# TensorE forms the last batch's weighed rows and residual in PSUM by diagonal products; VectorE alone adds those of the other batches

**Profile.** One profiled execution on the slowest core, in us unless ns is written; L12 is line 12 of the kernel. 1 busy time (PEld: TensorE's weight loads), 2 busy tenths in 40 slices (PEclk: granted clock), 3 DMA queues, 4 the chain that ended last, 5 costly groups with the idle time before them and its releaser, 6 DMA issues.

```text
span 257.8 us, 5011 instructions
## 1 busy us (share of the span) xinstructions
PE 227.3 (88%) x1416; PEld 193.5 (75%) x1416; DVE 149.8 (58%) x512; ACT 122.1 (47%) x314; POOL 148.3 (58%) x169
## 2 busy tenths in 40 slices
PE   7999899899989999999984999999999999980740
PEld 2478798697879797889973988888888877880740
DVE  2853462458556959489633556666666513548991
ACT  2273604922661632841702566666666635444450
POOL 0062584998889888555780166666555641435750
PEclk9999999999999999999997799999999999999595
DMA  5944057231441120224523255555545208523134
GB/s 171 373 147 104 0 170 241 83 81 42 123 124 44 62 83 21 85 82 144 184 88 98 66 163 163 149 150 154 155 141 160 88 0 286 207 80 81 63 111 154
DMA packets 21579, 31.72 MB, mean 123 GB/s; under 512 B 3248, under 2 KB 14257, under 8 KB 21556
## 3 DMA queue, kind: packets, MB, share of 16 engines
q1 hardware_dynamic: 17552, 22.46, 28.4%
q0 software_dynamic: 3456, 8.43, 9.5%
q10 hardware_dynamic: 548, 0.53, 0.6%
HBM read 19.70 MB, written 12.76 MB: 126 GB/s over the span
## 4 chain that ended last, share of the span: by engine, by line
PE 52%; DVE 17%; DMA 8%; issue 8%; POOL 7%; ACT 5%; SPq 1%; POOLq 0%; ACTq 0%; DVEq 0%
PE bank L329 14%; PE bank L330 11%; PE bank L331 11%; PE bank L588 4%; POOL x_slots L1319 4%; PE bank L371 3%; DMA xt_raw<-in_xT 3%; DMA x_slots<-x,slot 2%; DVE x L1214 2%; DVE stat_end L1227 2%; PE bank L609 2%; DVE xt_raw L1032 2%; PE bank L385 2%; DMA k_sb<-y_pairs 2%; DVE top_i L1012 1%
## 5 line engine op out<-in xcount | busy, mean ns | idle before, releaser
L1363 POOL DMA_INDIRECT y_pairs<-x_t,dst x40 | 38.9, 973 | 36.3 <-DVE dst L1172 29.8
L329 PE MATMUL bank<-wf_hi,ot_hi 128*128 x120 | 42.4, 353 | 1.1 <-issue 0.6
L1319 POOL DMA_INDIRECT x_slots<-x,slot x32 | 32.3, 1008 | 14.5 <-issue 8.3
L330 PE MATMUL bank<-wf_lo,ot_hi 128*128 x120 | 34.7, 289 | 0.0
L331 PE MATMUL bank<-wf_hi,ot_lo 128*128 x120 | 34.6, 288 | 0.0
L329 PEld LDWEIGHTS bank<-wf_hi,ot_hi 128*128 128x128 f32 x120 | 23.5, 196 | 7.9 <-issue 6.5
L329 PE MATMUL bank<-x1t_hi,wf_hi 128*128 128x512 f32 x64 | 26.2, 410 | 1.8 <-DVE xt_raw L1032 1.8
L331 PE MATMUL bank<-x1t_hi,wf_lo 128*128 128x512 f32 x64 | 25.3, 395 | 0.0
L330 PE MATMUL bank<-x1t_lo,wf_hi 128*128 128x512 f32 x64 | 25.2, 394 | 0.0
L1300 POOL TENSOR_TENSOR wf_lo<-stage,wf_hi 128x512 fp32r<-128x512 f32 x18 | 23.2, 1289 | 1.4
L330 PEld LDWEIGHTS bank<-wf_lo,ot_hi 128*128 128x128 f32 x120 | 23.8, 198 | 0.0
(11 more groups left out here) (178 smaller groups left out, 628.0 us busy)
## 6 DMA issues: line engine op xcount, KB each, us to landing
o_sb<-x_slots SPq DMA_DIRECT2D x40, 129.0 KB, 2.1
stage<-in_wffn SPq DMA_DIRECT2D x18, 256.0 KB, 2.7
x<-in_x SPq DMA_DIRECT2D x4, 512.0 KB, 7.4
out<-x SPq DMA_DIRECT2D x8, 256.0 KB, 2.5
xt_raw<-in_xT SPq DMA_DIRECT2D x3, 512.0 KB, 6.6
x_slots<-fill SPq DMA_DIRECT2D x9, 129.0 KB, 2.7
x<-in_watt SPq DMA_DIRECT2D x4, 256.0 KB, 6.0
k_sb<-y_pairs SPq DMA_DIRECT2D x2, 512.0 KB, 4.0
```

What stands on the lines that cost most here:

```text
L329: mm(o, w_hi, m_hi, start=start, stop=False, **more)
L330: mm(o, w_hi, m_lo, start=False, stop=False, **more)
L1319: pool.indirect_dma_start(out=x_scat, out_offset=bass.IndirectOffsetOnAxis(ap=slot[:, j, t:t + 1], axis=0), in_=x1[:, t, :], in_offset=Non ...
L1363: pool.indirect_dma_start(out=y_scat, out_offset=bass.IndirectOffsetOnAxis(ap=dst[:, j:j + 1], axis=0), in_=ey[:, u, :], in_offset=None, b ...
```

**Timings so far.**

| | before |
|---|---|
| median of 3 runs | 261.2 us (259.9 to 261.29) |
| time of the profiled execution | 259.67 us |
| its span | 257.8 us |
| mean granted TensorE clock | 0.961 |
| busy: PE / DVE / ACT / POOL | 227.3 / 149.8 / 122.1 / 148.3 us |
| chain that ended last, whole span | PE 52%, DVE 17%, DMA 8%, issue 8%, POOL 7%, ACT 5% |

**Computes.**

```python
x = layernorm(x + attention(x))                      # 4 batches x 512 tokens x 256
topk_w, topk_ids = top_k(softmax(x @ w_gate), 2)     # 8 experts, two for each token
topk_w = topk_w / sum(topk_w)
routed = sum over j of topk_w[j] * expert[topk_ids[j]](x)      # the weighed rows
shared = (silu(x @ Wg) * (x @ Wu)) @ w_sh_down
x = layernorm(x + routed + shared)                   # x on the right is the residual
```

**Change tried.** TensorE now starts batch 3's sums: before the products of `shared_dn(3, ...)` it adds, for each tile, the two rows of the pair through a diagonal matrix of their weights and the residual through the identity, all in plain float32, into the same PSUM bank. VectorE builds the eight 128x128 diagonals after `shared_lo(2, 1)`, ahead of the experts, in the tile `stage`, which therefore is no longer a home of a pair (five homes instead of six). VectorE's `combine` takes pairs 0 to 5; pairs 6 and 7 and `shared_out(3, ...)` are gone from it, and the moments and the norm of batch 3 read PSUM. ScalarE's weighing and GpSimd's adding are gone. VectorE's order after the experts is new.

```diff
...
         b_raw = k_sb[:, 0:3, :].rearrange("p a d -> p (a d)")
         fill = sb("fill", [P, DT])
+        diag = stage[:, :, :].rearrange("p a (t n) -> p (a t) n", n=P).rearrange("p (t j) n -> p t j n", j=TOPK)
         sg, hf = xt_raw[:, 0], xt_raw[:, 1]
         hh_hi = xt_hi[:, :, :, :].rearrange("p a k n -> p (a k) n")
...
         free = [homes(k_sb[:, :, :].rearrange("p t d -> p (t d)")),
                 homes(v_sb[:, :, :, :].rearrange("p t k n -> p (t k n)")[:, 0:TB * D]),
-                homes(stage[:, :, :].rearrange("p a n -> p (a n)")),
                 homes(x1_t[:, :, :].rearrange("p k n -> p (k n)")),
                 homes(q_t[:, :, :].rearrange("p k n -> p (k n)")),
                 homes(o_sb[:, :, :].rearrange("p t d -> p (t d)")[:, 0:TB * D])]
...
                 sp.wait_ge(ey_st[u], 16 * (NT // RING))
             for n in range(T // UNIT):
                 if n >= n_pair:
-                    sp.wait_ge(S["add_out"], n - n_pair + 1)
+                    sp.wait_ge(S["acc_out"], UNIT * (n - n_pair + 1))
                 rows = slice(2 * n * UNIT * P, 2 * (n + 1) * UNIT * P)
                 sp.dma_start(pair[n].rearrange("p i j d -> p i (j d)"),
                              y_scat[rows, :].rearrange("(i p j) d -> p i (j d)", p=P, j=TOPK)).then_inc(pair_in[n], 16)
...
                 if part != 0:
                     last.then_inc(S["sgu_mm"], 1)
+            def last_rows(o, t):
+
+                i = T - TB + t
+                pe.wait_ge(pair_in[i // UNIT], 16)
+                for j in range(TOPK):
+                    mm(o, diag[:, t, j, :], pair[i // UNIT][:, i % UNIT, j, :], start=(j == 0), stop=False)
+                mm(o, ident, x1[:, i, 0:D], start=False, stop=False)
+
             def shared_dn(b, h):
                 pe.wait_ge(S["shh_out"], CS * (b + 1))
...
                 m_hi, m_lo = hh(b)
                 for t in (2 * h, 2 * h + 1):
                     o = sum_bank(b, h)[:, (t % 2) * D:(t % 2 + 1) * D]
+                    if b == NB - 1:
+                        last_rows(o, t)
                     for c in range(CS):
                         w = slice(SH_DN + c * D, SH_DN + (c + 1) * D)
                         n = slice(t * P, (t + 1) * P)
                         last = split3(o, m_hi[:, c, n], m_lo[:, c, n], wf_hi[:, w], wf_lo[:, w],
-                                      c == 0, c == CS - 1)
+                                      c == 0 and b < NB - 1, c == CS - 1)
                 last.then_inc(S["sdn_mm"], 1)
...
             for c in range(CS - 1):
                 shared_gu(3, c)
             pe.wait_ge(S["ey_out"], NT)
+            pe.wait_ge(S["diag_out"], TB * TOPK)
             shared_dn(2, 0)
             shared_gu(3, CS - 1)
             shared_dn(2, 1)
...
                 activation(r, r, ACT.Identity, scale=nw[:, b, 1, t:t + 1], bias=nw[:, b, 3, t:t + 1]
                            ).then_inc(S["fin_out"], 1)
-            def weigh(n):
-
-                act.wait_ge(pair_in[n], 16)
-                act.wait_ge(S["wtop_out"], 1)
-                for i in range(n * UNIT, (n + 1) * UNIT):
-                    for j in range(TOPK):
-                        y = pair[n][:, i % UNIT, j, :]
-                        activation(y, y, ACT.Identity, scale=w_top[:, j, i:i + 1]).then_inc(S["wy_out"], 1)
-
-            shared_sg(2, 2)
-            shared_hh(2, 2)
-            shared_sg(2, 3)
-            shared_hh(2, 3)
-            weigh(0)
-            shared_sg(3, 0)
-            shared_hh(3, 0)
-            weigh(1)
-            shared_sg(3, 1)
-            shared_hh(3, 1)
-            weigh(2)
-            shared_sg(3, 2)
-            shared_hh(3, 2)
-            weigh(3)
-            shared_sg(3, 3)
-            shared_hh(3, 3)
+            for b, c in [(2, c) for c in range(AHEAD, CS)] + [(3, c) for c in range(CS)]:
+                shared_sg(b, c)
+                shared_hh(b, c)
             for b in range(NB - 1):
                 for t in range(TB):
                     apply_norm(b, t)
...
                 if h == 0:
                     dve.wait_ge(S[f"scattered{b}"], 16 * TOPK * TB)
                 if b >= EARLY_B:
-                    dve.wait_ge(S["acc_out"], (b - EARLY_B) * TB + 2 * h + 2)
+                    dve.wait_ge(S["acc_out"], b * TB + 2 * h + 2)
                 v.tensor_tensor(r, sum_bank(b, h)[:, :].rearrange("p (i d) -> p i d", i=2), r, ALU.add
                                 ).then_inc(S["sres_out"], 1)
...
             shared_out(1, 1)
             shared_h(2, 1)
             shared_lo(2, 1)
+            dve.wait_ge(S["wf_split"], 2 * NCH)
+            for t in range(TB):
+                for j in range(TOPK):
+                    i = T - TB + t
+                    v.tensor_scalar(diag[:, t, j, :], ident, w_top[:, j, i:i + 1], None, ALU.mult
+                                    ).then_inc(S["diag_out"], 1)
             def e_x_lo(j, u):
                 dve.wait_ge(S["xe_hi_out"], j + 1)
...
                     if j:
                         link(ins)
+            def last_sum(t):
+                return sum_bank(NB - 1, t // 2)[:, (t % 2) * D:(t % 2 + 1) * D]
+
             def last_moments(b, ts):
                 for t in ts:
+                    r = x1[:, b * TB + t, 0:D]
                     if b < EARLY_B:
-                        dve.wait_ge(S["add_out"], (b * TB + t) // UNIT + 1)
+                        dve.wait_ge(S["acc_out"], b * TB + t + 1)
+                    elif b < NB - 1:
+                        dve.wait_ge(S["sres_out"], 2 * b + t // 2 + 1)
                     else:
-                        dve.wait_ge(S["sres_out"], 2 * b + t // 2 + 1)
-                    last = v.bn_stats(stat_end[:, b, t, :], x1[:, b * TB + t, 0:D])
+                        dve.wait_ge(S["sdn_mm"], 2 * b + t // 2 + 1)
+                        r = last_sum(t)
+                    last = v.bn_stats(stat_end[:, b, t, :], r)
                 link(last)
                 for t in ts:
                     v.bn_aggr(mv[:, b, t, :], stat_end[:, b, t, :]).then_inc(S["bn_out"], 1)
             def apply_norm(b, t):
                 dve.wait_ge(S["ln_last_out"], t // 2 + 1)
-                r = x1[:, b * TB + t, 0:D]
-                v.tensor_scalar(r, r, mv[:, b, t, 0:1], nw[:, b, 1, t:t + 1], ALU.subtract, ALU.mult
-                                ).then_inc(S["fin_last_out"], 1)
+                v.tensor_scalar(x1[:, b * TB + t, 0:D], last_sum(t), mv[:, b, t, 0:1], nw[:, b, 1, t:t + 1],
+                                ALU.subtract, ALU.mult).then_inc(S["fin_last_out"], 1)
             def h_and_lo(b, c):
                 shared_h(b, c)
...
             for c in range(AHEAD, CS):
                 h_and_lo(2, c)
-            h_and_lo(3, 0)
+            shared_h(3, 0)
+            combine(0)
+            shared_lo(3, 0)
+            combine(1)
+            shared_h(3, 1)
+            combine(2)
+            shared_lo(3, 1)
+            last_moments(0, range(TB))
+            shared_h(3, 2)
+            combine(3)
+            shared_lo(3, 2)
             combine(4)
-            h_and_lo(3, 1)
-            last_moments(0, range(TB))
-            h_and_lo(3, 2)
+            shared_h(3, 3)
             combine(5)
+            shared_lo(3, 3)
+            last_moments(1, range(TB))
             shared_out(2, 0)
-            h_and_lo(3, 3)
-            last_moments(1, range(TB))
-            combine(6)
             shared_out(2, 1)
-            combine(7)
             last_moments(2, range(TB))
             for h in range(TB // 2):
-                shared_out(3, h)
                 last_moments(3, range(2 * h, 2 * h + 2))
             for t in range(TB):
                 apply_norm(NB - 1, t)
...
                 send(j, j % RING)
-            def sum_choices(n):
-
-                pool.wait_ge(S["wy_out"], TOPK * UNIT * (n + 1))
-                g.tensor_tensor(pair[n][:, :, 0, :], pair[n][:, :, 0, :], pair[n][:, :, 1, :], ALU.add
-                                ).then_inc(S["ysum_out"], 1)
-
-            def add_sum(n):
-                pool.wait_ge(S["ysum_out"], n + 1)
-                pool.wait_ge(S["sres_out"], n + 1)
-                r = x1[:, n * UNIT:(n + 1) * UNIT, 0:D]
-                g.tensor_tensor(r, pair[n][:, :, 0, :], r, ALU.add).then_inc(S["add_out"], 1)
-
-            sum_choices(0)
-            sum_choices(1)
-            add_sum(0)
-            sum_choices(2)
-            add_sum(1)
-            sum_choices(3)
-            add_sum(2)
-            add_sum(3)
             for b in range(NB - 1):
                 pool.wait_ge(S["bn_out"], (b + 1) * TB)
                 rstd(g, link, slice(b, b + 1)).then_inc(S["ln_out"], 1)
```

More of the change, by code:

```diff
@@ L205, in build @@
             eht_mm he_hi_out he_lo_out ey_mm ey_out
-            wy_out ysum_out add_out acc_out bn_out ln_out ln_last_out fin_out fin_last_out stored
+            diag_out acc_out bn_out ln_out ln_last_out fin_out fin_last_out stored
             dve_chain pool_chain""".split()
```

**Outcome.** Run time went down by 1.6%.

The change made the kernel faster: 257.12 us against 260.55 us, medians of 10 runs each (254.71 to 259.71 and 259.02 to 263.08). The ratio is 0.9841 with a 95% interval of 0.9791 to 0.9891. Some executions are disturbed and slower: the medians include them, the ratios don't, and the only trace of the last experiment is of one, so no lengths are read from it. By the ratio the change gains 4.1 us, by the medians 3.4.

The account below looks back on a forecast made before the run. VectorE was taken to set the end. Down products some 4 us earlier, with a stage of 11.2 us against 8.0, gave 2.6 us at full clock; with a possible clock loss of 2 to 3 us, 259.3 us, between 257.0 and 261.7.

Parts of the forecast that it names:

- The down products were to begin some 4 us earlier: Batch 3's down products, waiting for VectorE's last low part at 239.6 us, could begin at about 235 to 236.5.
- VectorE's stretch: From `shared_h(3, 0)` to the last low part: eight wide operations, 24 adds and one set of moments, about 17.7 us.
- the start was taken between 217.2 and 218.8: Start of `shared_h(3, 0)` on VectorE: 217.2 as ScalarE no longer weighs before it, or 218.8 as before.
- TensorE was to pay 5.4 us for twelve float32 products behind the wait: Last stage: twelve 256-wide products at about 0.45 us, plus 5.8 us of down products, 11.2 us against 8.0.
- If the clock fell again, 2 to 3 us of the gain were to be lost: TensorE's idle gap of some 4 to 5 us before batch 3's down products could halve the clock again.
- The strongest way to a loss: Half clock for the whole new stage, float32 products at half speed, TensorE done near 250.5: 262.5 us; slower 0.12.
- VectorE was said to be behind TensorE: End of the kernel before: TensorE is done at 247.76, but VectorE's last moments start only at 249.34.
- Earlier stores were to give some tenths: Stores of batches 0 to 2 go out earlier, which may give some tenths.
- The diagonals were to fit into VectorE's wait before the experts: Building the diagonals, about 1.5 us of VectorE, should fit into its wait before the experts.
- the rest of VectorE's work fitted under TensorE: Last stage: once the down products begin earlier, batch 3's other work on VectorE fits under TensorE.

Follow-up runs that it names:

- the last experiment: Kernel before with VectorE's moments of batch 0 moved from after the second to after the last low part of batch 3: 258.64 us against 259.40 us, ratio 0.9979.

**Why the prediction was right in direction and too small in size.**

The forecast was 1.9 us of gain, to 259.3 us: 2.6 us at full clock, cut by 0.7, for which it names only a possible fall of TensorE's clock. The medians differ by 3.4 us and the ratio says about 4.1 us. The direction and the mechanism held. The step that failed is a size: how much earlier the down products can begin, put at some 4 us and measured at 5.8. In the numbers below all times of the last stage are counted from the issue of the first pair's load.

**Main cause.** VectorE alone now adds batches 0 to 2, in an order that leaves it almost no waits. Between `shared_h(3, 0)` and batch 3's last low part it was idle for 7.55 us of 20.84 before and for 0.25 us of 16.86 after, though it had 16 more adds. Another 2.1 us went to adds that GpSimd held up: of the eight that stood there before, two waited about 1 us each for an add of GpSimd's to end, so that the eight took 5.5 us where eight take 3.4 after. And the stretch begins 1.8 us sooner, as ScalarE weighs nothing ahead of it. With this half of the change alone the kernel took 253.75 us against 260.01 us (ratio 0.9782), and the last moments came 5.2 us earlier in the last stage. TensorE's half is no part of the gain: alone it took 263.39 us against 260.01 us (ratio 1.0131). How the 5.2 us divide among waits, held-up adds and the earlier start isn't shown: with only the wait for GpSimd's sum moved behind batch 3's last low part in the kernel before, it took 258.64 us against 259.40 us (ratio 0.9979, interval 0.9937 to 1.0022).

**The down products were to begin some 4 us earlier.** Mis-sized, and this is most of the miss. They began 5.8 us earlier (21.7 us against 27.5). VectorE's stretch was put at 17.7 us and took 16.9: the eight wide operations follow each other every 0.60 us, not 0.65, and the adds every 0.43, not 0.45. And the start was taken between 217.2 and 218.8 in the time of the trace before, where the early end was right (217.0): ScalarE's weighing was the whole reason for the late one. At full clock the forecast had the last moments 2.6 us early and they came 4.3 us early; 1.5 us of that difference is this start, for which the sum had 235.5 (246.7 less 11.2). Read as absolute times the forecast of 235 to 236.5 looks right (235.33), but that execution was 1.35 us late before the stage began, so the match is luck.

**TensorE was to pay 5.4 us for twelve float32 products behind the wait, for a stage of 11.2 us at full clock.** Right: with twelve idle products put into TensorE's gap, so that the clock stayed full, it took 11.1 us. The Trainium skill, in "FP8 and Floating Point Precision", section TensorE Precision Notes, says that true float32 takes four passes through the array. The trace agrees, with 0.43 us from start to start for a 256-wide product against 0.12 us for one of the split ones.

**If the clock fell again, 2 to 3 us of the gain were to be lost.** This term was also mis-sized, with less weight. In the profiled execution the clock fell, but for 3.4 us instead of 6.8, and it cost 12.5 - 11.1 = 1.4 us. In the forecast the fall took 0.7 us off the gain. The strongest way to a loss, half clock for the whole stage with TensorE done near 250.5, doesn't add up: at half clock the products took twice as long (0.21 us instead of 0.12 for a split one), so by an estimate from these the stage would be about 21 us and end near 256. It didn't come.

**At the end of the kernel before, VectorE was said to be behind TensorE.** Right: with TensorE's gap filled by 28 idle products in the kernel before, TensorE was done 1.8 us sooner and the last moments didn't move (37.3 us against 37.1; 259.06 us against 260.01 us, ratio 0.9973). So the gain isn't the shorter time at half clock either.

**Earlier stores were to give some tenths.** Nothing to be seen: the end follows the last moments by 8.5 us before and 8.4 after.

**The diagonals were to fit into VectorE's wait before the experts.** Right: the eight took 1.65 us there, and VectorE still waited 1.0 us before its first operation for the experts.

**The sum as the runs give it.** With the start at 21.7 us and 12.5 us of TensorE, the last moments come at 34.3 us instead of 37.1, 2.8 us early in an execution that lost 1.4 us to the clock. At full clock they come 4.3 us early (32.8 us). The gain by the medians, 3.4 us, and by the ratio, 4.1, lies between. As forecast, the rest of VectorE's work fitted under TensorE: it waited 4.40 us for the last moments' sums.

**What the products cost.** VectorE alone brings the last moments at 31.9 us; with the products they come at 34.3, or 32.8 at full clock. In that form the diagonal products give away 0.9 to 2.4 us in the traces. With those of two of the four tiles issued ahead of the wait, in TensorE's idle gap, they come at 30.3 us and the kernel took 252.16 us against 259.40 us (ratio 0.9713). Only so does taking work from VectorE's end add to the gain, by 1.6 us in one trace each; the ratios of the two, 0.9713 and 0.9782, have overlapping intervals.

**What to carry to other kernels.**

A change of two halves should be costed and tried as two: here, in one trace each, one gave 5.2 us and the other took 2.4 back. Before you take work off the engine that sets the end, look at its idle time in that stretch; work that other engines do for it can cost more in waits than it saves, and doing it oneself in those waits was free here. Work moved to an engine that waits belongs in program order ahead of its wait, wherever its operands are there.

**What the runs showed of the hardware.**

VectorE's add of two SBUF operands (128x256 float32) took 0.43 us from start to start alone, but some that met an add of GpSimd's were held up by about 1 us. The timelines of VectorE (four adds) and of GpSimd in the kernel before:

```profile
222.79 2.87 DVE L1214 SCALAR_TENSOR_TENSOR x<-q_t,w_top,x 128x256 f32<-128x256 f32 x4 [1.92 <-DMA q_t<-y_pairs]
...
221.82 1.29 POOL L1374 TENSOR_TENSOR v_sb<-v_sb 128x512 f32<-128x512 f32 x1 [2.19 <-ACT v_sb L876]
223.08 1.38 POOL L1381 TENSOR_TENSOR x<-k_sb,x 128x512 f32<-128x512 f32 x1
```

The view of the source line gives the shortest, the median and the longest of each four in ns, and the starts of the first and the last:

```profile
L1214 DVE SCALAR_TENSOR_TENSOR x<-q_t,w_top,x x4: 481/550/1411, 222.8 to 225.2; 128x256 f32<-128x256 f32 x4
L1214 DVE SCALAR_TENSOR_TENSOR x<-o_sb,w_top,x x4: 477/480/1487, 234.1 to 235.4; 128x256 f32<-128x256 f32 x4
```

The four starting at 222.79 take 2.78 us, against 1.71 in the kernel after, and most of the difference is one add, which takes 1.41 us instead of 0.48: it starts at 223.32 and ends at 224.73, just after GpSimd's add of 223.08, which is over at 224.46. The mean of 0.70 us hides this. The Trainium skill, in "GPSIMD Engine Reference", section Specifications, says that GpSimd's SBUF interfaces are shared with VectorE and that VectorE's operations with two SBUF inputs contend. The trace agrees.

TensorE's granted clock fell to half (1.2 GHz) 3.0 us after the last product in the kernel after and 5.3 us after it in the kernel before, and stayed there for 3.4 and 6.8 us. With VectorE's half of the change alone the gap was as long as in the kernel after (3.56 us against 3.52), the clock fell 2.7 us into it, near 232.5, and came back only near 239.3, 6.8 us later:

```profile
232.00:233.00 1.00, 0.00 (x0) 0.74 0.00 0
...
239.00:240.00 1.00, 1.00 (x9) 0.84 0.73 250
```

So two gaps of like length were followed by times at half clock that differ by a factor of two. With 0.9 us of idle time left in the gap the clock didn't fall. And half clock cost nothing where VectorE set the end: with VectorE's half alone the down products were done 1.5 us ahead of the last moments in spite of it.
